# Attention over 64 blocks: where in a block's sixteen units x and y's second half are turned

**Profiler page.** How to read it: one execution, slowest core, us unless ns; L and a number is a source line. 1 busy time by engine, 2 the same in 40 slices (tenths; PEclk the granted TensorE clock), 3 DMA queues, 4 the chain that set the end, 5 groups by cost and what they waited for, 6 DMA issues and landing times. The chain is left out here.

```text
span 2184.5 us, 77480 instructions
## 1 busy us (share of the span) xinstructions
PE 2061.1 (94%) x30286; PEld 1587.9 (73%) x30286; DVE 1878.2 (86%) x4646; ACT 1922.7 (88%) x4210; POOL 1398.9 (64%) x1455
## 2 busy tenths in 40 slices
PE   5999979999999999999999999999999999979999
PEld 3666657777777778777777778787777878746666
DVE  7999967989888799998879989998899999857776
ACT  5899958999999899999989999998899999859997
POOL 2444535777777677777767777776787777722221
PEclk9999989999999999999999999999999999989999
DMA  7888837999999899999999999999999999949998
GB/s 209 154 156 153 159 60 123 175 165 176 169 171 176 133 173 170 174 174 168 170 142 162 170 175 173 174 176 151 152 172 176 171 173 173 164 83 176 179 179 181
DMA packets 1341581, 355.54 MB, mean 163 GB/s; under 512 B 1321760, under 2 KB 1340192, under 8 KB 1341216
## 3 DMA queue, kind: packets, MB, share of 16 engines
q1 hardware_dynamic: 1341216, 350.59, 100.5%
HBM read 14.68 MB, written 8.39 MB: 11 GB/s over the span
## 5 line engine op out<-in xcount | busy, mean ns | idle before, releaser
L1013 POOL TENSOR_TENSOR probs_split<-probs,probs_split 128x512 f16<-128x512 f32 (+1 forms) x1026 | 1155.5, 1129 | 390.4 <-ACT probs_split L1303 272.8
L1355 DVE CUSTOM_DVE_ANT_0 probs<-score_ps,mask,neg_qk_scale 128x512 f32<-128x512 f32 (+1 forms) x1028 | 730.5, 723 | 44.8 <-PE score_ps L1125 44.8
L1287 ACT ACTIVATE probs<-probs,minus_max 128x512 f32<-128x512 f32 (+1 forms) x1027 | 717.2, 698 | 19.5 <-DVE minus_max L1355 14.1
L1147 PEld LDWEIGHTS y_ps<-v_parts,probsT 128*128 128x128 f16 x11904 | 464.5, 98 | 70.8 <-DMA probsT<-probs_split 4.8
L1147 PE MATMUL y_ps<-v_parts,probsT 128*128 128x64 f16 x11904 | 513.7, 193 | 2.2 <-DMA probsT<-probs_split 1.9
L1303 ACT ACTIVATE probs_split<-probs 128x512 f16<-128x512 f32 (+1 forms) x770 | 470.3, 611 | 14.6 <-DMA probsT<-probs_split 6.6
L1122 PE MATMUL score_ps<-k_parts,q_parts 64*128 64x384 f16 (+3 forms) x2604 | 379.2, 286 | 8.1 <-DVE k_parts L1347 2.7
L1125 PE MATMUL score_ps<-k_parts,q_parts 64*128 64x384 f16 (+3 forms) x2604 | 379.3, 286 | 0.0
L1122 PEld LDWEIGHTS score_ps<-k_parts,q_parts 64*128 64x128 f16 x2604 | 197.9, 94 | 115.1 <-DVE minus_max L1355 30.6
L1054 PE MATMUL item_ps<-wo_split,yT_parts 128*128 128x256 f16 x1560 | 215.1, 275 | 39.6 <-DVE yT_parts L1347 35.1
L1054 PE MATMUL item_ps<-b_xT,wk_split 128*128 128x128 f16 x3168 | 221.5, 220 | 1.9 <-DVE v_parts L1347 1.5
(11 more groups left out here) (172 smaller groups left out, 3476.2 us busy)
## 6 DMA issues: line engine op xcount, KB each, us to landing
probsT<-probs_split SPq DMA_TRANSPOSE x1025, 3.9
out_x<-x_resident SPq DMA_DIRECT2D x64, 128.0 KB, 2.0
x_resident<-in_L_attn_x SPq DMA_DIRECT2D x56, 128.0 KB, 2.6
h_a<-in_L_ffn_w_up SPq DMA_DIRECT2D x1, 1024.0 KB, 6.1
scratch_a<-in_L_ffn_w_down SPq DMA_DIRECT2D x1, 1024.0 KB, 8.2
x_resident<-in_L_attn_x SPq DMA_DIRECT2D x2, 512.0 KB, 9.6
raw_q_a<-in_L_attn_Wq SPq DMA_DIRECT2D x1, 1024.0 KB, 11.9
raw_k_a<-in_L_attn_Wk SPq DMA_DIRECT2D x1, 1024.0 KB, 11.9
```

The lines of the kernel that those rows point to most:

```text
L1013: nc.gpsimd.tensor_tensor(parts_of[ring(at, v)][:, LO, low_columns(place_of(at, v))], probs[v % NBUF][:, cols], parts_of[ring(at, v)][:, H ...
L1147: last = nc.tensor.matmul(out, pt[ring(at, v)][:, low * a + t, :], vr[:, slot, b, h * DH:(h + 1) * DH], start=(n == 0), stop=(n == len(pas ...
L1287: nc.scalar.activation(probs[v % NBUF][:, cols], probs[v % NBUF][:, cols], ACT.Exp, bias=bias[:, j % 2, h:h + 1], scale=-1.0, accum_out=su ...
L1355: nc.vector.tensor_tensor_reduce(out=probs[v % NBUF][:, cols], in0=score_ps[v % NBUF][:, cols], in1=mask_of(at, v), scale=w.neg_qk_scale[: ...
```

**Starting point.**

| | before |
|---|---|
| median of three runs | 2181.22 us |
| the profiled execution's own time | 2186.5 us |
| its span, mean granted TensorE clock | 2184.5 us, 0.991 |
| busy in the span: TensorE, ScalarE, VectorE, GpSimd | 94%, 88%, 86%, 64% |
| busy in the stretch from 400 to 1800 us, attention alone | TensorE 1356.90, ScalarE 1280.99, VectorE 1241.58, GpSimd 1070.25 us of 1400 |

**Reference program.**

```python
def _L0_attn_ref(x, Wq, Wk, Wv, Wo):          # x: [4, 2048, 256], H, dh = 16, 64
    bl = LOCAL_RADIUS + 1                     # 128 tokens in a block
    q = jnp.einsum('bld,dhk->blhk', x, Wq) / jnp.sqrt(jnp.asarray(dh, x.dtype))
    k = jnp.einsum('bld,dhk->blhk', x, Wk)
    v = jnp.einsum('bld,dhk->blhk', x, Wv)
    ...                                       # side_k, side_v: of sums over 16 tokens
    k_cat = jnp.concatenate([kb, side_k[:, None] ...], axis=2)   # left, own, right block, side
    logits = jnp.einsum('bnqhd,bnkhd->bnhqk', qb, k_cat) + bias[None, :, None]
    probs = _softmax_with_extra_logit(logits, axis=-1)
    y = jnp.einsum('bnhqk,bnkhd->bnqhd', probs, v_cat)
    return jnp.einsum('blhk,hkd->bld', y.reshape(B, L, H, dh), Wo)
x = x + 0.5 * _L0_ffn_ref(_layernorm(x, axis=-1), L0_ffn_w_up, L0_ffn_w_down)
x = x + _L0_attn_ref(_layernorm(x, axis=-1), L0_attn_Wq, L0_attn_Wk, L0_attn_Wv, L0_attn_Wo)
x = x + 0.5 * _L0_ffn_ref(_layernorm(x, axis=-1), L0_ffn_w_up, L0_ffn_w_down)
```

**Modification.** x is turned at the start of unit 2, into `y_ps[0]`, once y's first half of the block before is evicted from it. y's second half is turned at the end of unit 5, into `y_ps[1]`. The first values matmul of a block (unit 4) waits until x is evicted from `y_ps[0]`. In the evictions of one unit a turned half of y comes last, so in unit 6 it stands behind `Q1`.

```diff
-    V1, Q0, Q1, XTR, YT1, K0, OUTP, K1, YT0, V0 = PLAIN = range(10)
+    V1, XTR, Q0, Q1, YT1, K0, OUTP, K1, YT0, V0 = PLAIN = range(10)
...
-    PIECES = [[(V1, 0)], [(V1, 1)], [(Q0, 0)], [(Q0, 1)], [(Q1, 0)], [(Q1, 1)], [(XTR, 0), (OUTP, 0)], [(OUTP, 1)],
-              [(K0, 0), (YT1, 0)], [(K0, 1)], [(OUTP, 2)], [(OUTP, 3)], [(K1, 0)], [(K1, 1)],
+    PIECES = [[(V1, 0)], [(V1, 1)], [(XTR, 0), (Q0, 0)], [(Q0, 1)], [(Q1, 0)], [(Q1, 1), (YT1, 0)], [(OUTP, 0)], [(OUTP, 1)],
+              [(K0, 0)], [(K0, 1)], [(OUTP, 2)], [(OUTP, 3)], [(K1, 0)], [(K1, 1)],
               [(YT0, 0), (V0, 0)], [(V0, 1)]]
-    XTR_SLOT = 6
+    XTR_SLOT = 2
...
-                    return y_ps[int(kind != YT0)], None
+                    return y_ps[int(kind == YT1)], None
...
-            return [(j, k) for k, piece in PIECES[h] if piece == N_PIECES[k] - 1] + ([(j, side)] if side else [])
+            done = [(j, k) for k, piece in PIECES[h] if piece == N_PIECES[k] - 1]
+            turned_y = [(n, k) for n, k in done if k in (YT0, YT1)]
+            return [x for x in done if x not in turned_y] + ([(j, side)] if side else []) + turned_y
...
                 if h == 0:
-                    pe.wait_ge(lo_done, at.before(j))
+                    pe.wait_ge(lo_done, at.item(j, XTR) + 1)
...
                 if kind == XTR:
-                    y_done.wait(pe, at.halves + 2 * j - 1)
+                    pe.wait_ge(lo_done, at.item(j - 1, YT0) + 1)
                     turn_x(bank, at.blocks + j + 2)
...
                 if kind == YT1:
-                    pe.wait_ge(lo_done, at.item(j, XTR) + 1)
                     turn_y(1, at.halves + 2 * j - 1)
```

More of the change, by code:

```diff
@@ L698, in attention_phase @@
 def attention_phase(nc, w):
-    V1, Q0, Q1, XTR, YT1, K0, OUTP, K1, YT0, V0 = PLAIN = range(10)
+    V1, XTR, Q0, Q1, YT1, K0, OUTP, K1, YT0, V0 = PLAIN = range(10)
     SK0, SK1, SV0, SV1 = range(10, 14)
-    FIRST_ORDER = [SK1, V1, Q0, Q1, SV1, XTR, YT1, K0, OUTP, K1, YT0, V0]
-    LAST_ORDER = [V1, Q0, Q1, XTR, YT1, K0, SK0, OUTP, K1, YT0, V0, SV0]
+    FIRST_ORDER = [SK1, V1, XTR, Q0, Q1, SV1, YT1, K0, OUTP, K1, YT0, V0]
+    LAST_ORDER = [V1, XTR, Q0, Q1, YT1, K0, SK0, OUTP, K1, YT0, V0, SV0]
     BANK_OF = {V1: 0, Q0: 1, Q1: 0, K0: 0, OUTP: 1, K1: 0, V0: 1, SK1: 1, SV1: 1, SK0: 0, SV0: 0}
```

**Predicted.** TensorE was taken to bound the kernel: 34 us from the removed projection wait, less a new scores wait rather more than half paid, left 16 us gained, hence 2165 us, 8 times in 10 between 2146 and 2186.

**Effect.** Run time stayed within half a per cent, down by 0.28%.

The changed kernel takes 2177.16 us, the median of 12 runs (2172.04 to 2178.7), against 2181.18 us for the kernel before in as many runs: a ratio of 0.9972, with an interval from 0.9962 to 0.9981. By the ratio that is 6 us (4 by the two medians), where 16 were forecast.

What follows compares the result with a forecast made beforehand.

Steps and rivals of the forecast that it cites:

- TensorE sets the pace: In the attention, TensorE was taken as the limit: busy for 1356.90 of the 1400 us between 400 and 1800.
- the new wait fully paid: TensorE's new wait at the scores costs its whole 0.42 us a block; 0.11 us times 64, 7 us, is left: 2174 us.
- the output projection's wait goes: TensorE's wait for y's turned second half at the projection's third piece, 0.53 us a block, should vanish: 34 us over 64 blocks.
- a maximum behind the turned y would hold up the scores: Head 11's maximum on VectorE comes 1.05 us later, TensorE 0.63 us later: scores of heads 14 and 15 wait up to 0.42 us.
- the wait for VectorE's y stays: TensorE's short wait for VectorE's y, 10.3 us in all, passes from x's turn to y's turn and stays.
- 0.25 as likeliest: Likeliest case: the new wait at the scores rather more than half paid, about 0.25 us a block gained, 16 us.

**Why the direction was right and the size wrong.**

**The main cause.** SyncE issues the 16 transposes of a block's probabilities one behind the other on one queue. Each issue takes 1.44 us on average and the next follows 0.10 us later, so the queue needs 24.6 us a block. The kernel before took 24.57 us in most blocks by TensorE's own order (what a block takes when no transpose comes late), just at the queue's pace; the change shortens that order to 24.2 us, which the queue can't follow, and 17 of 52 blocks took over 24.6 us, with TensorE, ScalarE and VectorE standing before transposes that came late. The run that shows it: with one transpose of 16 left out, and the other 15 as long and as late to land as ever, the changed kernel took 2151.37 us, a ratio of 0.9847 to the kernel before, against 0.9972 with all 16. The queue took back about 27 of 33 us against the kernel before. That SyncE's issuing is full, and not the DMA engines that move the data, is read from a kernel that transposed half the tiles: the DMA engines' share of the stretch (their packets' times added up) fell from 1.12 to 0.53, and an issue still took 1.37 us; no run changed the time of an issue alone.

**That TensorE sets the pace: the step that failed.** The forecast took TensorE's 1356.90 busy us of 1400 for the only limit and worked out a sum of TensorE's waits alone. It gave the queue of transposes no term, saying only that no transfer is added. It was right for the kernel before and no further down: the next limit lay within 0.1 us a block. With half of each transpose's tiles left out, the kernel before took 2176.98 us and the changed one 2150.07, so the change is worth 26.9 us where the queue has room, more than the 16 us forecast. The measured 2177.16 us lies within the forecast's range of 2146 to 2186 us, and near the 2174 us of its case with the new wait fully paid, by luck, as neither counts the queue.

**That the output projection's wait goes.** Right. TensorE waited 30.2 us between 400 and 1800 for the turned second half of y, and after the change that row was gone.

**That a maximum behind the turned y would hold up the scores, up to 0.42 us a block.** Right in place and upper bound: 0.41 us in each of 54 waits, 22.3 us. The forecast took rather more than half of it as paid; it was paid in full. That is no reason for the small gain, though: with y turned one unit later the wait fell to 4.6 us and the kernel took 2179.87 us, a ratio of 0.9973, as TensorE's wait for late transposes grew from 10.5 to 33.8 us. That kernel exchanged one wait for the other.

**That the wait for VectorE's y stays.** Wrong by a small amount: weight loads waited 10.3 us for it before and 3.8 us after. An undisturbed block gained 0.39 us (24.57 to 24.18, with half the tiles transposed), with the maximum's wait paid in full, where the forecast counted 0.11 for that case and 0.25 as likeliest. Of the 0.39, idle time of the matmuls makes 0.17; the other 0.22 went from TensorE's busy time (23.97 to 23.74 us a block), which a sum of idle waits can't hold. The weight loads' wait for y, 10.2 us before and 1.2 us after in these two kernels, or 0.16 us a block, may be most of it; that is not shown.

**Why the queue wasn't seen.** SyncE has no busy row on the page of the profile, as issuing is not counted. The view of its waits in the kernel before even put 623.1 us down to waiting for GpSimd, though 94% of the issues started over 0.2 us after GpSimd had finished their data:

```profile
SPq L987 <- POOL probs_split L1013: 623.1, 721, 2.3
```

SyncE's timeline merges its issues into one row. Dividing that row by its issues, 301.41 us by 196 or 1.54 us each, proves nothing by itself: the same kernel with half the tiles transposed, in which no transpose came late, gives 300.88 by 196, the same 1.54 us.

```profile
1159.78 301.41 SPq L987 DMA_TRANSPOSE probsT<-probs_split  x196
1159.64 300.88 SPq L988 DMA_TRANSPOSE probsT<-probs_split  x196
```

What tells is an issue's own time. In the kernel before it is 1.44 us on average, and with the 0.10 us to the next it fills the whole 1.54 us; with half the tiles it is 1.35 us, and finished data stand for 0.35 us before their issue instead of 1.31.

The Trainium skill's page "DMA: Bandwidth & Descriptors" (section "Issuing engines are not separate DMA queues") calls the time a sequencer takes to initiate a DMA "usually small relative to the DMA itself". This case differs: 1.44 us of issue stands beside 4.0 us from issue to landing, and it is the issue that adds up.

**What to carry to other kernels.**

Before a wait of the pacing engine is priced, the next limit should be priced too, the issuing engines included: take an issue's own time and the gap behind it where nothing is waited for, multiply by the issues of one round, and compare with the round's length. Here 1.44 and 0.10 us, 16 times, made 24.6 us beside 24.57 us of block, which leaves next to nothing to gain from TensorE's order. A stretch divided by its issues doesn't do for this, as it gives the round's own length back whether there is room or not; how long finished data stand before their issue shows which it is.

A change that looks spent may only be blocked: with y turned a unit later the order itself needs 23.6 us a block, and 2122 us were measured with room for it, in a kernel that leaves out one transpose of 16. Fewer, larger transposes were not tried.

**What was not expected of the hardware.**

The issue of a transpose hardly depends on its size: 1.22 us at the median with four tiles, 1.29 us with eight. And it has a second, longer kind. Of the 910 issues between 400 and 1800 us of the changed kernel, 152 took over 1.7 us (2.09 on average; the other 758 1.30), and during every one of these 152 a 16 KB packet of the instruction queue was in flight, against 109 of the 758; the kernel before shows 159 of 160. These packets are this row of the profile's page after:

```profile
q8 instruction: 239, 3.92, 0.8%
```

By these numbers the long issues cost some 120 us of SyncE's 1400 (152 times 0.79), which is more than the 27 us that the queue took back. The Trainium skill's page "Runtime: NRT & Kernel Launch" (section "Instruction fetch mechanics") says that instructions are refilled in 16 KiB blocks over a DMA queue and that the cost is mostly hidden. The size agrees with the packets. Whether the cost is hidden here is open: if the fetches cause the long issues, it is not, but no run took the fetches away, and that they do is read from the coincidence alone.
